# Attention jobs moved ahead of the features, one relu given to VectorE, and two more W2 chunks in three passes

## The chip, the cores and the metric

One core of one Trainium2 chip runs the whole program. The metric is the device time of one execution in microseconds (us): the median of several runs.

## What is computed

The input x has 32 sequences of 256 rows of 128 channels: 8192 rows, float32. Three residual layers follow one another:

```python
x = x + 0.5 * ffn(layernorm(x))      # experts: one clean weight set, seven times one perturbed set
x = x + attention(layernorm(x))
x = x + 0.5 * ffn(layernorm(x))
```

The feed-forward layer mixes eight experts, `gelu(x @ W1 + b1) @ W2 + b2` each, with a softmax router on the rows normalised once more, with 512 hidden channels. Expert 0 has the given weights, the other seven share one perturbed copy, so two weight sets are multiplied and the router's probabilities are summed over the seven.

Attention is linear attention with 16 heads of 8 channels. Queries and keys of a head are mapped to 64 positive features; the scores are taken in chunks of causal form, summed with the values, and divided by the sum of the scores:

```python
qp = relu(einsum('bhtd,hdm->bhtm', q, proj)); kp = relu(einsum('bhtd,hdm->bhtm', k, proj))
aw = einsum('bhtm,bhsm->bhts', qp, kp) * causal
out = (aw @ v) / (aw.sum(-1) + 1e-6) @ Wout.T + bout     # what the reference's steps over chunks of 128 sum up to
```

## The kernel before

Rows are worked in 16 tiles (NT) of 512 (SUB = 4 groups of 128 rows); everything stays in SBUF between layers, and PSUM's eight banks are handed out by name. Each engine has its own program, one `block` function per engine, and the order of the work is written out by hand: semaphores count upwards, and a `wait_ge` holds everything behind it on that engine. Three stages follow one another: the first feed-forward layer (clean pass, then perturbed pass), attention (16 iterations of `attn_body`, i), and the last feed-forward layer (16 iterations of `ffn_body`).

**Attention on TensorE (PE)** (lines 1434 to 1562). An iteration has four steps, one for each group g of four heads. A step of PE is, in this order: a job of `jobs_before`; four feature matmuls of the next group (`features`, line 1454: both halves of the queries to banks 0 and 4, then both halves of the keys to banks 1 and 5; 64-row tiles of the array); a job of `jobs_behind`; the scores of this group (`scores`: the diagonal blocks of sequence b = 0 to banks 2 and 3, of b = 1 to banks 0 and 1, line 1471; then the blocks below the diagonal to banks 4 and 5, line 1482; 64-row tiles); and the product of the masked scores of the group before with the values (`context`, lines 1504 and 1507; 32-column tiles). The jobs are matmuls over the whole 128 x 128 array for the next tile: the projection to queries (step 0, behind) or to values (step 1, before) and keys (step 1, behind), the transposes of normalised rows (step 2, before), and the output projection of tile i - 2 (step 3, behind). All but the values' use bank 7, called X_BANK. `mm3` (lines 1253 to 1257) multiplies float32 in three passes of float32r: high by high, low by high, high by low.

The scores of b = 1 overwrite banks 0 and 1, and the cross blocks banks 4 and 5. So before b = 1 PE waits for the relus of banks 0 and 1, and before the cross blocks for all four:

```python
for b in range(NSEQ):
    if b == 1 and more:
        pe.wait_ge(feat_ready, 4 * (step + 1) + 2)
```

**ScalarE (ACT)** (line 516 on) takes the four relus of a step (line 526), in the order query 0, key 0, query 1, key 1; then by the step the high half of queries or keys (`qk_high`, L542), the copies of transposed rows (`rows_copied`, L425 and L556), the cross blocks' copies (L534) and the context's copy (L551). **VectorE (DVE)** (line 1132 on) masks the diagonal blocks (`diag_masked`, L1087, four a step), and takes the low halves of queries and keys (`qk_low`, L1120), the values (L1128), the residual sum of `attn_finished` (L1116), the reciprocals (L1104), the statistics of the next rows (`stats`) and their normalisation (`normalise`, line 898, four instructions (x - mean) * rstd). **GpSimd (POOL)** (line 713 on) adds the output bias, takes low halves (`rows_low`, L704), computes `rstd_pow` and multiplies context by reciprocal (`ctx_multiplied`). SP issues the DMAs that copy query and key parts into the stacks (L375) and place numerators and denominators (L382, L383).

**The last stage** (`ffn_body` on each engine): for eight chunks k (four of each weight set) PE makes the hidden chunk (`ffn_hidden`, mm3), ACT the gelu (L436), and PE the output product three chunks later (`ffn_output`, lines 1376 to 1390). A chunk in LOW_POOL or LOW_DVE is multiplied in three float32r passes (L1385 to L1387), for which ACT rounds a high half (L440) and POOL (L675) or DVE (L1033) subtracts the low half; the others are one float32 product (L1389, two instructions). Before the change, chunks 1, 3, 5 and 7 are of the first kind:

```python
HIGH_ACT, HIGH_DVE, LOW_POOL, LOW_DVE = (1, 3, 5, 7), (), (1, 7), (3, 5)
```

## Time and profile before

| | |
|---|---|
| median of three runs | 920.67 us (920.51 to 920.85) |
| the profiled execution: its own time | 918.93 us |
| the profiled execution: span from first to last instruction | 916.8 us |
| mean granted TensorE clock | 0.998 |
| busy: PE, DVE, ACT, POOL | 880.0, 642.4, 565.8, 436.1 us |
| first features of attention | 285.3 us |
| first hidden chunk of the last stage | 682.3 us |

The profile is one execution, seen by the hardware profiler. Times are counted from the start of the span. PE is TensorE's matmuls, PEld its weight loads, which overlap them. "L1471" is line 1471 of the kernel. In a timeline a row merges neighbouring instructions of one line; x counts instructions, and a float32 matmul counts as two. What stands in brackets is the idle time of that engine ahead of the row and what ended it. Tile names are those of the program; the last stage's hidden chunks live in the tiles called qf and its yT in kf, and qk_stack holds their high and low halves.

### The profile page before, as it was taken

Reading aid. Unit: us, or ns where it says so; the run is one execution under the profiler, and the core shown is the slowest. Engines: PE = TensorE matmul, PEld = TensorE weight load, DVE = VectorE, ACT = ScalarE, POOL = GpSimd, SP = SyncE. Lnnn points to the kernel's source line nnn. Section 1 sums busy time; section 2 is a strip of 40 time slices with the busy share of each in tenths; the row PEclk is TensorE's granted clock in tenths of the full one; section 3 lists DMA queues with packets and bytes.
Section 4 is the critical chain, followed back from the end, with each engine's and each line's share of the span. In section 5 each row is a group of like instructions: output and inputs, shape, how many; then the busy total and the mean of one; then the engine's idle time right before and its main releaser. Section 6 shows DMA issues by size and latency. Waiting matters only on the chain.

```text
span 916.8 us, 25115 instructions
## 1 busy us (share of the span) xinstructions
PE 880.0 (96%) x8434; PEld 621.9 (68%) x8434; DVE 642.4 (70%) x1962; ACT 565.8 (62%) x1043; POOL 436.1 (48%) x473
## 2 busy tenths in 40 slices
PE   1999999999999999999999999999999999999997
PEld 1555656566666777777777777777776666666665
DVE  6888888765567677777777777777758565665563
ACT  1565666554556666666666666666656767776775
POOL 8354433899931122212221222222118788788884
PEclk9999999999999999999999999999999999999999
DMA  8100000000003344443333334434400000000000
GB/s 213 35 0 11 0 0 0 1 0 0 0 0 93 99 112 117 116 114 99 97 98 98 97 106 114 106 100 115 116 36 24 11 23 19 15 23 11 23 23 24
DMA packets 46786, 52.53 MB, mean 57 GB/s; under 512 B 8032, under 2 KB 25952, under 8 KB 46752
## 3 DMA queue, kind: packets, MB, share of 16 engines
q1 hardware_dynamic: 44736, 51.60, 20.6%
q10 hardware_dynamic: 2016, 0.47, 0.2%
q8 instruction: 22, 0.36, 0.2%
q14 instruction: 12, 0.10, 0.0%
HBM read 5.58 MB, written 4.19 MB: 11 GB/s over the span
## 4 chain that ended last, share of the span: by engine, by line
PE 86%; DVE 5%; ACT 5%; issue 3%; POOL 1%; ACTq 0%; DVEq 0%; POOLq 0%
PE bank L1471 12%; PE bank L1255 7%; PE bank L1504 7%; PE bank L1257 6%; PE bank L1256 6%; PE bank L1482 6%; PE bank L1389 6%; PE bank L1329 6%; PE bank L1288 6%; PE bank L1454 4%; PE bank L1507 3%; PE bank L1250 3%; PE bank L1263 2%; PE bank L1437 2%; PE bank L1446 2%
## 5 line engine op out<-in xcount | busy, mean ns | idle before, releaser
L1087 DVE TENSOR_TENSOR aw<-bank,causal 128x512 f32<-128x512 f32 x256 | 160.6, 684 | 90.8 <-PE bank L1471 90.1
L1471 PE MATMUL bank<-qf,kf 64*128 64x128 f32 x2048 | 135.2, 279 | 3.9 <-ACT kf L526 2.6
L1471 PEld LDWEIGHTS bank<-qf,kf 64*128 64x128 f32 x2048 | 122.9, 188 | 22.5 <-ACT kf L526 6.9
L534 ACT COPY aw<-bank 128x512 f32<-128x512 f32 x128 | 68.7, 589 | 76.3 <-PE bank L1482 76.3
L526 ACT ACTIVATE qf<-bank 128x512 f32<-128x512 f32 x128 | 76.9, 601 | 50.8 <-PE bank L1454 50.8
L704 POOL TENSOR_TENSOR anTl<-xnT,anTh 128x512 fp32r<-128x512 f32 x14 | 18.0, 1287 | 186.8 <-ACT anTh L556 186.8
L685 POOL TENSOR_TENSOR ez<-two,z 128x32 f32<-128x32 f32 x16 | 87.3, 5456 | 8.1 <-DVE z L1050 8.1
L784 POOL TENSOR_TENSOR ez_all<-two,z_all 128x32 f32 x16 | 86.5, 5439 | 1.0 <-DVE z_all L977 1.0
L1504 PE MATMUL bank<-aw,v_aug 128*32 128x256 f32 x1024 | 80.2, 385 | 0.0
L526 ACT ACTIVATE kf<-bank 128x512 f32<-128x512 f32 x128 | 77.6, 606 | 0.0
L711 POOL TENSOR_TENSOR ctxnT<-ctxv,rden 128x512 f32<-128x512 f32 x15 | 19.3, 1286 | 110.0 <-DVE rden L1104 110.0
L1482 PE MATMUL bank<-qf,kf 64*128 64x128 f32 x1024 | 69.6, 275 | 0.0
L1288 PE MATMUL bank<-qf,w_clean 128*128 128x512 f32 x128 | 68.8, 622 | 0.0
L436 ACT ACTIVATE qf<-bank,b_clean 128x512 f32<-128x512 f32 x64 | 44.0, 688 | 38.6 <-PE bank L1257 38.5
L898 DVE TENSOR_SCALAR xn<-x_all,mean_var,rstd 128x128 f32 (+1 forms) x192 | 63.7, 377 | 0.2
L1482 PEld LDWEIGHTS bank<-qf,kf 64*128 64x128 f32 x1024 | 62.4, 188 | 0.2
L1329 PE MATMUL bank<-qf,w_perturbed 128*128 128x512 f32 x128 | 60.1, 592 | 0.0
L436 ACT ACTIVATE qf<-bank,b_perturbed 128x512 f32<-128x512 f32 x64 | 44.0, 688 | 25.2 <-PE bank L1257 25.1
L1104 DVE RECIPROCAL rden<-den 128x128 f32<-128x128 f32 x64 | 57.9, 928 | 0.7 <-DMA ctxv<-ctxT 0.7
L472 ACT ACTIVATE qf<-bank,b_perturbed 128x512 f32<-128x512 f32 x64 | 43.9, 687 | 22.5 <-PE bank L1257 21.1
L1255 PE MATMUL bank<-xnTh,w1h_perturbed 128*128 128x512 f32 x96 | 56.7, 591 | 0.7 <-issue 0.7
L920 DVE SCALAR_TENSOR_TENSOR x_all<-bank,prob,x_all 128x128 f32 (+1 forms) x128 | 36.0, 344 | 28.5 <-PE bank L1263 28.5
(222 smaller groups left out, 2076.7 us busy)
## 6 DMA issues: line engine op xcount, KB each, us to landing
qk_stack<-qk_high SPq DMA_DIRECT2D x128, 128.0 KB, 2.6
qk_stack<-qk_low SPq DMA_DIRECT2D x128, 128.0 KB, 2.6
den<-ctxT SPq DMA_DIRECT2D x32, 128.0 KB, 2.1
ctxv<-ctxT SPq DMA_DIRECT2D x32, 128.0 KB, 2.0
out_x<-x_all SPq DMA_DIRECT2D x16, 256.0 KB, 2.3
x_all<-in_L_attn_x SPq DMA_DIRECT2D x7, 512.0 KB, 7.1
w_clean<-in_L_ffn_W SPq DMA_DIRECT2D x2, 256.0 KB, 4.0
x_all<-in_L_attn_x SPq DMA_DIRECT2D x2, 256.0 KB, 6.0
```

The source lines that it names most:

```text
L436: nc.scalar.activation(hid[k % 4][:, :], H_BANK[k % 3][:, :], ACT.Gelu_apprx_tanh, bias=b1c[e][:, c:c + 1]).then_inc(hid_ready, 1)
L526: nc.scalar.activation(dst[2 * (g % 2) + y][:, :], src[y][:, :], ACT.Relu).then_inc(feat_ready, 1)
L534: nc.scalar.copy(aw[g % 2][:, :, e, :, P:S], CROSS_BANK[e][:, :].rearrange("p (b y t) -> p b y t", b=NSEQ, y=2)).then_inc(cross_ready, 1)
L685: nc.gpsimd.tensor_tensor(ez[:, :, :], two[:, :, :], z[:, :, :], ALU.pow).then_inc(ez_ready, 1)
L784: nc.gpsimd.tensor_tensor(ez_all[:, bass.ds(t * SUB, SUB), :], two[:, :, :], z_all[:, bass.ds(t * SUB, SUB), :], ALU.pow).then_inc(ez_read ...
L1087: V.tensor_tensor(blocks, DIAG_BANK[b][e][:, :].rearrange("p (y k t) -> p y k t", y=2, k=2), causal[:, :].unsqueeze(1).unsqueeze(1).to_bro ...
L1255: mm(dst, wh, high[:, :], start=True, stop=False)
L1288: mm(Y_BANK[0][:, :], w2[0][:, k, :], hid[k][:, :], start=(k == 0), stop=(k == FC - 1)).then_inc(hid_used, 1)
L1329: mm(PY_BANK[:, :], w2[1][:, k, :], hid[k][:, :], start=(k == 0), stop=(k == FC - 1)).then_inc(hid_used, 1)
L1471: last = mm(DIAG_BANK[b][e][:, at:at + P], k[rows, cols], q[rows, cols], start=True, stop=True)
L1482: last = mm(CROSS_BANK[e][:, at:at + P], k[rows, b * S:b * S + P], q[rows, b * S + P:(b + 1) * S], start=True, stop=True)
L1504: mm(C_BANK[rows, b * S:(b + 1) * S], keys, scored[:, 0:S], start=(y == 0 and b == 0), stop=False, tile_position=(0, j * VW), skip_group_c ...
```

## The change

1. PE: `jobs_before` and `jobs_behind` become `jobs`, and every job stands ahead of the features of its step. The job of step 1 is values, then keys.
2. The relu of key half 0 (bank 1) is DVE's (`key_features`, a `tensor_scalar` with max), with a semaphore of its own. ACT keeps query 0, query 1, key 1, in this order. PE's waits are split over the two semaphores.
3. The rows of the next tile are normalised by ACT (four Identity activations a tile, with scale rstd and bias -mean * rstd) in step 3 of the iteration before, and no longer by DVE in step 0. POOL computes the bias (`rows_shift`, two small instructions) behind `rstd_pow`, which stands ahead of `ctx_multiplied` now.
4. DVE: `attn_finished` goes behind the masks of step 3, `stats` from the end of step 3 to step 2, ahead of the reciprocals.
5. Last stage: chunks 2 and 6 are multiplied in three passes as well; ACT makes their high halves, DVE their low halves. ACT's casts stand behind the copies of logT and yT of the same k.

```diff
-        HIGH_ACT, HIGH_DVE, LOW_POOL, LOW_DVE = (1, 3, 5, 7), (), (1, 7), (3, 5)
+        HIGH_ACT, HIGH_DVE, LOW_POOL, LOW_DVE = (1, 2, 3, 5, 6, 7), (), (1, 7), (2, 3, 5, 6)
...
-                    if k in HIGH_ACT:
-                        act.wait_ge(hid_ready, K2 * t + k + 1)
-                        nc.scalar.copy(hidh[k % 4], hid[k % 4][:, :]).then_inc(high_act, 1)
                     if k == 1:
                         act.wait_ge(logT_psum, t + 1)
                         nc.scalar.copy(logT[:, :], L_BANK[:, 0:P]).then_inc(logT_ready, 1)
...
-                    if k == 5 and not last:
-                        xnT_copy(n + 1)
                     if k == 6:
                         act.wait_ge(hid_used, K2 * t + FC)
                         nc.scalar.activation(yT[0][:, :], Y_BANK[0][:, :], ACT.Identity,
                                              bias=b2c[0][:, 0:1]).then_inc(y_ready, 1)
+                    if k in HIGH_ACT:
+                        act.wait_ge(hid_ready, K2 * t + k + 1)
+                        nc.scalar.copy(hidh[k % 4], hid[k % 4][:, :]).then_inc(high_act, 1)
+                    if k == 5 and not last:
+                        xnT_copy(n + 1)
...
             def features(i, g, first):
-                for y in range(2):
-                    for a, (src, dst) in enumerate(((Q_BANK, qf), (KEY_BANK, kf))):
-
-                        act.wait_ge(feat_psum, 4 * (GROUPS * i + g) + 2 * (a + 1))
-                        if y == 0 and a == 0 and not (first and g < 2):
-
-                            act.wait_ge(cross_psum, 2 * (GROUPS * i + g - 1))
-                        if first and g == 0 and y == 1 and a == 1:
-                            act.wait_ge(ytok_psum, 2 * NT)
-                        nc.scalar.activation(dst[2 * (g % 2) + y][:, :], src[y][:, :], ACT.Relu).then_inc(feat_ready, 1)
+
+                for a, y in ((0, 0), (0, 1), (1, 1)):
+                    src, dst = ((Q_BANK, qf), (KEY_BANK, kf))[a]
+                    act.wait_ge(feat_psum, 4 * (GROUPS * i + g) + 2 * (a + 1))
+                    if y == 0 and not (first and g < 2):
+                        act.wait_ge(cross_psum, 2 * (GROUPS * i + g - 1))
+                    if first and g == 0 and a == 1:
+                        act.wait_ge(ytok_psum, 2 * NT)
+                    nc.scalar.activation(dst[2 * (g % 2) + y][:, :], src[y][:, :], ACT.Relu).then_inc(feat_ready, 1)
+
+            def normalise(n, tile):
+
+                act.wait_ge(shift_ready, n - NT - 1)
+                act.wait_ge(xnT_psum, n)
+                for g in range(SUB):
+                    last = nc.scalar.activation(xn[:, g, :], x[:, bass.ds(tile * SUB + g, 1), :], ACT.Identity,
+                                                bias=shift[:, g:g + 1], scale=rstd[:, g:g + 1])
+                last.then_inc(xn_ready, 1)
...
                     elif not last:
                         features(i + 1, 0, False)
+                    if first and g == 1:
+                        normalise(NT + 2, 2)
                     if g == 2 and not last:
                         rows_copied(i + NT + 2, xnTh if before_last else anTh)
+                    if g == 3 and not (before_last or last):
+                        normalise(i + NT + 3, after)
                     if g < 2 and not last:
                         qk_high(i + 1, g)
                     cross_copied(i, g, first)
...
+            def rows_shift(n):
+
+                pool.wait_ge(rstd_ready, n + 1)
+                step = Steps(pool, shift_step, n - NT - 1)
+                step(nc.gpsimd.tensor_tensor(mean_rstd[:, :], mv[:, :, 0], rstd[:, :], ALU.mult))
+                nc.gpsimd.tensor_tensor(shift[:, :], zeros[:, :], mean_rstd[:, :], ALU.subtract).then_inc(shift_ready, 1)
...
                     rows_low(i + NT + 2, *((xnTh, xnTl) if before_last else (anTh, anTl)))
+                if not (before_last or last):
+                    pool.wait_ge(xn_ready, i + NT + 3)
+                    rstd_pow(i + NT + 3)
+                    rows_shift(i + NT + 3)
                 if not first:
                     ctx_multiplied(i - 1, second)
-                if not (before_last or last):
-                    rstd_pow(i + NT + 3)
...
+            def key_features(i, g, first):
+
+                dve.wait_ge(feat_psum, 4 * (GROUPS * i + g + 1))
+                if not (first and g < 2):
+                    dve.wait_ge(cross_psum, 2 * (GROUPS * i + g - 1))
+                V.tensor_scalar(kf[2 * (g % 2)][:, :], KEY_BANK[0][:, :], 0.0, None, ALU.max).then_inc(key_ready, 1)
+
+            def attn_body(i, par, after, first=False, second=False, before_last=False, last=False):
 
                 for g in range(GROUPS):
                     if g == 1 and not last:
                         values(i + 1, 1 - par)
-                    if g == 3 and not (first or second):
-                        attn_finished(i - 2, i - 2)
+                    if g < 3:
+                        key_features(i, g + 1, first)
+                    elif not last:
+                        key_features(i + 1, 0, False)
                     diag_masked(i, g, first)
                     if g < 2 and not last:
                         qk_low(i + 1, g)
-                    if g == 0 and not last:
-                        dve.wait_ge(xnT_psum, i + NT + 2)
-                        normalise(i + NT + 2, following)
+                    if g == 3 and not (first or second):
+                        attn_finished(i - 2, i - 2)
+                    if g == 2 and not (before_last or last):
+                        dve.wait_ge(shift_ready, i + 1)
+                        stats(i + NT + 3, after)
                     if not first:
...
-                    if g == 3 and not (before_last or last):
-                        stats(i + NT + 3, after)
...
-                pe.wait_ge(feat_ready, 4 * (step + 1))
+                pe.wait_ge(feat_ready, 3 * (step + 1))
+                pe.wait_ge(key_ready, step + 1)
                 for b in range(NSEQ):
                     if b == 1 and more:
-                        pe.wait_ge(feat_ready, 4 * (step + 1) + 2)
+                        pe.wait_ge(feat_ready, 3 * (step + 1) + 1)
+                        pe.wait_ge(key_ready, step + 2)
...
                 if more:
-                    pe.wait_ge(feat_ready, 4 * (step + 2))
...
-            def jobs_before(i, g, last):
-
-                if g == 1 and not last:
-                    pe.wait_ge(diag_ready, 4 * (GROUPS * i + g - 1) + 1)
-                    v_projected(i + 1)
-                if g == 2 and not last:
-                    pe.wait_ge(qk_low_ready, 2 * (i + 2))
-                    xn_transposed(i + NT + 2)
-
-            def jobs_behind(i, g, first, second, last):
+            def jobs(i, g, first, second, last):
 
                 if g == 0 and not last:
                     pe.wait_ge(xnT_split, i + NT + 2)
@@ -1526,8 +1558,13 @@
                         pe.wait_ge(attn_added, i - 1)
                     qk_projected(i + 1, 0)
                 if g == 1 and not last:
+                    pe.wait_ge(diag_ready, 4 * (GROUPS * i + g - 1) + 1)
+                    v_projected(i + 1)
                     pe.wait_ge(qk_low_ready, 2 * (i + 1) + 1)
                     qk_projected(i + 1, 1)
+                if g == 2 and not last:
+                    pe.wait_ge(qk_low_ready, 2 * (i + 2))
+                    xn_transposed(i + NT + 2)
...
             def attn_body(i, par, first=False, second=False, last=False):
                 for g in range(GROUPS):
                     step = GROUPS * i + g
-                    jobs_before(i, g, last)
+                    jobs(i, g, first, second, last)
 
                     if first and g == 0:
-                        pe.wait_ge(feat_ready, 4)
+                        pe.wait_ge(feat_ready, 3)
+                        pe.wait_ge(key_ready, 1)
...
                         features(i, g + 1)
                     elif not last:
                         features(i + 1, 0)
-                    jobs_behind(i, g, first, second, last)
```

The loops' `following` argument goes; the first iteration's rows (tile 2) are normalised by ACT in step 1, their shift is computed by POOL ahead of attention. DVE takes the first key relu, `key_features(0, 0, True)`, behind the last sum of the first layer.

## Rows read from the trace of the kernel before

**Rows 1.** Page, part 4: the chain that ended last, shares by engine.

```profile
PE 86%; DVE 5%; ACT 5%; issue 3%; POOL 1%; ACTq 0%; DVEq 0%; POOLq 0%
```

**Rows 2.** One attention iteration: busy us (instructions) of PE, PEld, DVE, ACT, POOL; PEclk; DMA.

```profile
438.00:462.90 24.90, 24.65 (x363) 19.36 (x362) 18.24 (x37) 15.92 (x31) 4.99 (x6) 1.00 0.39 105
```

**Rows 3.** Timeline of PE, steps 1 to 3: start, us, instructions (count) [idle before].

```profile
443.98 0.72 PE L1454 MATMUL bank<-qk_stack,proj_parts 64*128 64x512 f32 x4
444.63 0.50 PE L1255 MATMUL bank<-anTh,wqk_h 128*128 128x512 f32 x1
...
445.52 2.06 PE L1471 MATMUL bank<-qf,kf 64*128 64x128 f32 x32
447.41 1.06 PE L1482 MATMUL bank<-qf,kf 64*128 64x128 f32 x16
448.40 0.64 PE L1504 MATMUL bank<-aw,v_aug 128*32 128x256 f32 x8
...
449.99 0.65 PE L1250 MATMUL bank<-ident,xn 128*128 128x128 f32 x4
450.57 0.73 PE L1454 MATMUL bank<-qk_stack,proj_parts 64*128 64x512 f32 x4
451.14 1.05 PE L1471 MATMUL bank<-qf,kf 64*128 64x128 f32 x16
452.36 1.16 PE L1471 MATMUL bank<-qf,kf 64*128 64x128 f32 x16 [0.16 <-ACT kf L526]
453.35 1.15 PE L1482 MATMUL bank<-qf,kf 64*128 64x128 f32 x16
454.43 0.64 PE L1504 MATMUL bank<-aw,v_aug 128*32 128x256 f32 x8
...
455.87 0.73 PE L1454 MATMUL bank<-qk_stack,proj_parts 64*128 64x512 f32 x4
...
461.93 0.73 PE L1454 MATMUL bank<-qk_stack,proj_parts 64*128 64x512 f32 x4
```

**Rows 4.** Timeline of ACT in step 2: the four relus.

```profile
451.22 0.60 ACT L526 ACTIVATE qf<-bank 128x512 f32<-128x512 f32 x1 [1.64 <-PE bank L1454]
451.71 0.59 ACT L526 ACTIVATE kf<-bank 128x512 f32<-128x512 f32 x1
...
452.67 0.62 ACT L526 ACTIVATE kf<-bank 128x512 f32<-128x512 f32 x1
```

**Rows 5.** Timeline of DVE in step 2: the masks, two reciprocals.

```profile
452.23 2.61 DVE L1087 TENSOR_TENSOR aw<-bank,causal 128x512 f32<-128x512 f32 x4 [1.51 <-PE bank L1471]
454.76 1.75 DVE L1104 RECIPROCAL rden<-den 128x128 f32<-128x128 f32 x2
```

**Rows 6.** Groups by line and shape: busy us, mean ns of one | idle before, in all.

```profile
L1087 DVE TENSOR_TENSOR aw<-bank,causal 128x512 f32<-128x512 f32 x256 | 160.6, 684 | 90.8 <-PE bank L1471 90.1
...
L908 DVE CAST anTh<-xnT 128x512 fp32r<-128x512 f32 x10 | 4.2, 421 | 0.8 <-ACT xnT L425 0.8
```

**Rows 7.** Timeline of PE at the start of attention.

```profile
288.10 1.05 PE L1454 MATMUL bank<-qk_stack,proj_parts 64*128 64x512 f32 x4 [1.29 <-ACT kf L526]
```

**Rows 8.** One microsecond at the start of attention, columns as in rows 2.

```profile
289.00:290.00 1.00, 1.00 (x4) 0.82 (x3) 0.00 (x0) 1.00 (x3) 0.52 (x1) 0.50 0.66 191
```

**Rows 9.** One iteration of the last stage, columns as in rows 2.

```profile
761.60:775.70 14.10, 14.01 (x67) 9.52 (x66) 8.39 (x34) 10.02 (x17) 11.50 (x10) 1.00 0.07 19
```

**Rows 10.** Timeline of PE in the last stage: chunk 2, hidden 6, chunk 3.

```profile
778.05 1.02 PE L1389 MATMUL bank<-qf,w_clean 128*128 128x512 f32 x2
...
779.15 0.39 PE L1256 MATMUL bank<-xnTl,w1h_perturbed 128*128 128x512 f32 x1
...
779.61 0.39 PE L1385 MATMUL bank<-qk_stack,w2h_clean 128*128 128x512 f32 x1
...
780.31 0.40 PE L1255 MATMUL bank<-xnTh,w1h_perturbed 128*128 128x512 f32 x1
```

**Rows 11.** Timeline of DVE in the last stage: the low half of chunk 3.

```profile
777.46 0.68 DVE L1033 TENSOR_TENSOR qk_stack<-qf,qk_stack 128x512 fp32r<-128x512 f32 x1
```

More of the change, by code:

```diff
@@ L556, in rows_copied, with attn_body @@
                 nc.scalar.copy(high[:, :], X_BANK[:, :]).then_inc(xnTh_step, 1)
-            def attn_body(i, first=False, second=False, before_last=False, last=False):
+            def attn_body(i, after, first=False, second=False, before_last=False, last=False):
                 for g in range(GROUPS):
@@ L600, in _ @@
             features(0, 0, True)
-            attn_body(0, first=True)
-            attn_body(1, second=True)
+            attn_body(0, 3, first=True)
+            attn_body(1, 4, second=True)
             with act.Fori(2, NT - 2) as i:
-                attn_body(i)
-            attn_body(NT - 2, before_last=True)
-            attn_body(NT - 1, last=True)
+                attn_body(i, (i + 3) % NT)
+            attn_body(NT - 2, None, before_last=True)
+            attn_body(NT - 1, None, last=True)
             ffn_body(NT, 2 * NT, first=True)
@@ L1130, in values @@
                                 ALU.add).then_inc(v_ready, 1)
-            def attn_body(i, par, following, after, first=False, second=False, before_last=False, last=False):
+            def key_features(i, g, first):
[4 more added lines that the diff above has]
+            def attn_body(i, par, after, first=False, second=False, before_last=False, last=False):
                 for g in range(GROUPS):
@@ L1212, in _ @@
             add_perturbed(NT - 1)
-            attn_body(0, 0, 2, 3, first=True)
-            attn_body(1, 1, 3, 4, second=True)
+            key_features(0, 0, True)
+            attn_body(0, 0, 3, first=True)
+            attn_body(1, 1, 4, second=True)
             with dve.Fori(2, NT - 2, 2) as i:
-                attn_body(i, 0, (i + 2) % NT, (i + 3) % NT)
-                attn_body(i + 1, 1, (i + 3) % NT, (i + 4) % NT)
-            attn_body(NT - 2, 0, 0, None, before_last=True)
-            attn_body(NT - 1, 1, None, None, last=True)
+                attn_body(i, 0, (i + 3) % NT)
+                attn_body(i + 1, 1, (i + 4) % NT)
+            attn_body(NT - 2, 0, None, before_last=True)
+            attn_body(NT - 1, 1, None, last=True)
             ffn_body(0, 1, 0, first=True)
```

10 lines of the change are left out of this document (added).

## The prediction

> **What bounds the kernel.** I read the chain that ended last first: 86% of it is PE [rows 1]. So a change is worth what it takes out of PE's own sequence or out of PE's waits. Next the busy times by stage. An attention iteration lasts 24.90 us, three in a row alike to the hundredth, and PE is busy in 24.65 of them; DVE is at 18.24 and ACT at 15.92 [rows 2]. An iteration of the last stage lasts 14.1 us, with PE at 14.01, ACT at 10.02 and DVE at 8.39 [rows 9]. "Busy" hides the losses that matter, as a matmul's time overlaps its neighbour's. The third view, PE's timeline, shows them as distances between starts [rows 3]. From features to features, step 1 takes 6.59 us, step 2 5.30 and step 3 6.06; step 0 has the remaining 6.95.
>
> Three losses are in these rows. **The relus in step 2.** Its features are followed by the scores at once. The scores of b = 0 start 0.57 us after the features; those of b = 1 overwrite banks 0 and 1 and start only after the second relu, at 452.36, where that relu ended at 451.71 + 0.59 = 452.30 [rows 3, 4]. The 32 diagonal instructions take 2.21 us (451.14 to 453.35), against 1.89 in step 1 (445.52 to 447.41). Step 1's number holds about 0.10 for the entry from a job, which step 2 doesn't pay (the first half of step 2 runs for 0.90: 1.05 less the overlap of its last matmul, see below), so the wait costs 0.42. The cross blocks then take 1.08 against 0.99, since the fourth relu ends at 453.29: 0.09 more. **The transposes of step 2.** The context of step 1 lasts 1.59 us to the transposes, that of step 2 1.44 to the features: 0.15 of waiting for the low half of the keys. **Changes of the array's tiling.** Features and scores use 64-row tiles, jobs the whole array. Features cost 0.65 us ahead of a job and 0.57 ahead of scores, and scores 0.10 more behind a job: a job between them costs 0.18 beyond its work. A job of three passes costs 0.89 there (444.63 to 445.52), while three passes inside a run of full-array work cost 0.70 [rows 3, 10].
>
> **Jobs in front.** PE's work stays, in another order. In steps 0, 1 and 3 scores follow features directly: 3 x 0.18. In step 1 the keys' job also joins the values' job, 0.89 becomes 0.70: 0.19. Sum 0.73 an iteration. The transposes' wait goes too, 0.15: the keys' job stands a scores-time earlier, their high and low halves are done while the step runs. The Trainium skill, TensorEngine Tiling (Array Packing), Key Properties, says that changing the tiling mode, not merely the tile, drains the array; the rows agree, at 0.18 a removed pair.
>
> Each job's waits move ahead of the features. Step 0's queries' job uses X_BANK and so waits for `attn_finished`, which now comes behind the masks of step 3. Masks start 1.66 us after the features (452.23 - 450.57) and last 2.48 where PE isn't late, so that sum ends at about 4.8; a step's features, scores and context take 4.78 us plus the new wait. It is covered by some 0.1 to 0.2, and if the cover is gone it costs its lateness, tenths at most. `projected` and the transposes find their inputs over 1 us early. SP's queue keeps its order, and its stack DMAs start earlier by as much as the keys.
>
> **The relus, now in every step.** The jobs behind had covered them in three steps; now all four are like step 2, with the key's on DVE. Price: the four features end 0.73 after their start [rows 3]. DVE wakes 0.04 after a matmul (the first half of the scores ends at 451.14 + 1.05, the mask starts at 452.23) [rows 3, 5]; I take twice that, 0.08. The relu itself, 512 values from PSUM, isn't in the trace. Its bounds are the 0.42 us of the cast from SBUF and the 0.68 of the mask's product out of PSUM [rows 6]; I take 0.68, as it also reads PSUM. PE goes on 0.06 behind the end. That is 1.55 after the features; a dense PE would need it at 1.36 (0.57 + 0.90, less the 0.11 by which a weight load precedes its matmul). Loss 0.19, bounds 0 (0.73 + 0.04 + 0.42 + 0.06 = 1.25) and 0.51 (all that step 2 pays now). The query relu on ACT ends earlier, at 1.25 (0.65 + 0.60) [rows 4]; the third one of ACT ends at about 2.2, as the cross blocks ask for it at 2.3.
>
> The Trainium skill, VectorE: DVE Perf Modes, Why PSUM operands drop a tier, says that a PSUM operand in float32 keeps VectorE at one element a cycle. By that rule 0.42 is out of reach, which rows 6 agree with as far as they go; with 0.42 the loss of 0.19 would be nothing.
>
> DVE must be there in time. It gains 4 x 0.68 and loses the normalisation, four instructions in 1.10 us (this and the statistics' 1.2 are of the same timeline, not among the rows): 18.24 + 2.72 - 1.10 = 19.9 of some 24.3. Step 2 is the tight one: masks until 4.1, statistics 1.2, two reciprocals 1.75 [rows 5], so free at 7.0, when the next key relu wants it at 6.9. I add 0.05. ACT drops four relus (0.48 each in a row) and takes four small activations in step 3, at most 1.8 us, behind its relus at 2.2: the cross copies start at 3.75 to 4.0 and end at 5.1, still ahead of the next features, at 5.9 with the job in front. POOL's new chain (statistics at 5.3, two microseconds of small instructions) is ready about 0.8 before ACT asks. These three are costed at nothing; uncovered, each costs PE its own lateness.
>
> **Sum of an iteration:** -0.42 - 0.09 - 0.15 - 0.73 + 4 x 0.19 + 0.05 = -0.58, so 24.3. Fifteen such iterations: -8.7. The last, with no jobs, gains 3 x 0.32 = 1.0. At the start PE idles 1.29 us for relus [rows 7], and a microsecond later the granted clock is 0.50, the 1.2 GHz level [rows 8]. The queries' job, 0.89 at the high level, now fills part of that idle time: about 1.5, bounds 0 (DVE's first key relu comes later than ACT's did) and 3 (the idle time and as much again for work at the low level); less 0.4 for ACT's normalisation once in step 1. Attention: -10.8.
>
> **Last stage.** A float32 chunk costs 1.10 - 0.23 = 0.87 (778.05 to 779.15, which holds one pass of 0.23), a three-pass chunk 0.70 (779.61 to 780.31) [rows 10]. Two chunks x 0.17 x 16 = -5.4. ACT gets 2 x 0.62 and DVE 2 x 0.69 an iteration, to 11.3 and 9.8 of 13.8. What could be late is the low half of chunk 3, which waits for that of chunk 2 and the steps between: it now ends at 778.14 [rows 11], about 0.4 later after the change, while PE asks at 779.3. Chunk 6's is wanted only two outputs into the next iteration.
>
> **Total:** -16.2 from 918.93, the profiled execution's own time, is 902.7. The median lies 1.74 above that execution: forecast 904.5.
>
> **The rivals.**
> - **Attention's new wait eats its gain (slower).** PE loses more per step than 0.19, because DVE, with 19.9 us of work, reaches key half 0 late, step after step. Without that term the change gives 15 x 1.39 + 1.5 + 1.1 + 5.4 = 28.9; over 64 steps the break-even is 0.45 a step. At step 2's present 0.51 it is 64 x 0.51 - 28.9 = +3.7: 924.4. For it: step 2 pays just this today. Against: then the second of ACT's relus set it, 0.25 us later than DVE should be.
> - **The relu hides.** DVE needs nearer 0.42: the loss is nothing, another 15 x 0.81 and 0.6: 891.7. Against: rows 6 for a PSUM source.
> - **The tiling changes don't pay.** The drain shows up elsewhere (a job ahead of features instead of behind): 0.73 x 15 = 11 is lost, 915.5. Against: the transposes already stand in front of step 2 and its scores show no penalty.
> - **The last stage gains nothing**, as PE waits at chunk 2 or 6 for a low half: 909.9. A wait of 0.34 an iteration does it.
>
> **Numbers.** Forecast 0.52 (its own range 899 to 910), relu hides 0.12, last stage nothing 0.11, tiling doesn't pay 0.12, partial mixtures beyond these 0.05 below and above, slower 0.08. The range that leaves out 2 in 10 is 893 to 916: it cuts the slower case and part of the hidden relu. Faster by over 0.2% (1.8 us, about what a measurement of this kernel tells from no change) 0.91, within it 0.02, slower 0.07.
>
> **What the profile after should show.** Right if: features to features takes about 6.8, 5.55, 6.1 and 5.85 us in steps 0 to 3; scores start 0.57 behind the features everywhere; a `tensor_scalar` of 0.6 to 0.7 us stands in DVE ahead of the masks; PE's gap before b = 1 names key and DVE and is under 0.3; the last stage's iteration is 13.75 us and L1389 has half its instructions. Wrong if the gap before b = 1 nears 0.5, if features wait for cross copies or X_BANK, or if PE stops ahead of chunk 3's or 6's product.

## The result and the profile after

The median fell from 920.59 us to **912.55 us**: ratio 0.9921, 95% interval 0.9907 to 0.9934: 0.8% faster, more than the 0.2% within which the prediction would have called it no change. The forecast was 904.5 in a range of 893 to 916: the direction held, the range held, and half of the gain did not come (8.0 us of 16.1). The profiled execution took 914.54 us with a span of 912.8, at the slow end of its four runs (911.27 to 914.54); against the span before, 916.8, that is 4.0 less. A single execution can be disturbed: of the six of a later run, with banks 0 and 1, one took 973.53 us at a granted clock of 0.855; the median given for that run, 902.99, counts it, the ratio does not (902.75 without it).

The busy times, one attention iteration and one iteration of the last stage, and two stretches at the start of attention (columns as in [rows 2]):

```profile
440.00:464.62 24.62, 24.53 (x364) 19.67 (x362) 19.83 (x37) 15.59 (x30) 5.43 (x7) 1.00 0.41 107
727.00:740.70 13.70, 13.62 (x68) 9.89 (x67) 10.56 (x38) 10.61 (x18) 11.63 (x10) 1.00 0.07 19
289.00:290.00 1.00, 0.43 (x4) 0.45 (x6) 0.47 (x1) 0.00 (x0) 0.82 (x5) 1.00 0.78 195
296.00:300.00 4.00, 2.96 (x11) 2.02 (x13) 1.44 (x3) 1.68 (x5) 0.00 (x0) 0.57 0.00 0
```

The load is what was forecast: DVE at 19.83 (19.9 forecast), ACT at 15.59. But the iteration fell only from 24.90 [rows 2] to 24.62, and PE is still busy in all but 0.09 of it. As in the kernel before, the loss has to be read in the distances between starts. PE's timeline after, steps 0 and 1, beside [rows 3]:

```profile
440.24 0.73 PE L1493 MATMUL bank<-qk_stack,proj_parts 64*128 64x512 f32 x4
440.81 2.23 PE L1512 MATMUL bank<-qf,kf 64*128 64x128 f32 x32
442.88 1.06 PE L1523 MATMUL bank<-qf,kf 64*128 64x128 f32 x16
443.87 0.64 PE L1545 MATMUL bank<-aw,v_aug 128*32 128x256 f32 x8
...
445.31 1.16 PE L1485 MATMUL bank<-wv_t,xnT 128*128 128x128 f32 x8
446.22 0.47 PE L1294 MATMUL bank<-anTh,wqk_h 128*128 128x512 f32 x1
...
447.09 0.74 PE L1493 MATMUL bank<-qk_stack,proj_parts 64*128 64x512 f32 x4
447.67 2.24 PE L1512 MATMUL bank<-qf,kf 64*128 64x128 f32 x32
449.74 1.06 PE L1523 MATMUL bank<-qf,kf 64*128 64x128 f32 x16
```

The order is the forecast one: jobs, features, scores 0.57 us behind them (440.24 to 440.81), cross blocks, context. The diagonal scores take 2.07 us from their start to that of the cross blocks (440.81 to 442.88; 447.67 to 449.74 again). Without a wait, two halves of 1.05 less 0.16 of overlap each make 1.79. So a step loses **0.28 us, not 0.19**. DVE's timeline in the same step shows why:

```profile
441.14 0.69 DVE L1167 TENSOR_SCALAR kf<-bank 128x512 f32<-128x512 f32 x1 [1.26 <-PE bank L1493]
441.99 2.48 DVE L1117 TENSOR_TENSOR aw<-bank,causal 128x512 f32<-128x512 f32 x4 [0.16 <-PE bank L1512]
```

The relu lasts 0.69, as taken. But it starts 0.90 after the features' start, which is 0.17 behind the modelled end of the fourth matmul (0.73), where I had allowed 0.08. (The 0.16 in the row of the masks is something else: VectorE idle until the first sixteen scores are done.) The page of the profile sums the waits over all 64 steps: the weight loads of the diagonal scores sat idle for 20.5 us, half of it put down to this relu.

```profile
L1512 PEld LDWEIGHTS bank<-qf,kf 64*128 64x128 f32 x2048 | 131.1, 189 | 20.5 <-DVE kf L1167 10.2
L1167 DVE TENSOR_SCALAR kf<-bank 128x512 f32<-128x512 f32 x64 | 44.1, 690 | 52.2 <-PE bank L1493 51.4
```

Where the rest went is seen when the span is cut at events that both kernels have (first and last features, the first and last transpose of logits in the last stage):

| stretch | before | after | difference |
|---|---|---|---|
| start to the first features | 285.31 | 286.20 | +0.90 |
| iteration 0 of attention | 22.07 | 25.09 | +3.02 |
| all other attention, to the last features | 364.27 | 359.78 | -4.49 |
| last features to the first logits | 15.53 | 16.02 | +0.49 |
| first to last logits (15 periods) | 212.29 | 207.84 | -4.45 |
| from there to the end | 17.38 | 17.88 | +0.50 |

The first row is no part of the change: it precedes attention, where the kernels of this study differ by two small POOL instructions and a memset at most, and in their profiled executions the first features stand between 284.9 and 287.9.

**The start of attention.** Timeline of ACT, then PE, in iteration 0:

```profile
295.52 0.69 ACT L556 ACTIVATE qk_high<-bank,bqk_sb 128x512 fp32r<-128x512 f32 x1 [3.83 <-DMA qk_stack<-qk_low]
...
297.04 0.79 PE L1294 MATMUL bank<-anTh,wqk_h 128*128 128x512 f32 x1 [2.73 <-DVE qk_low L1150]
```

The next tile's `qk_high` may not overwrite its source before the first tile's stack transfers have landed. The keys' job waits for its low half, and now stands ahead of the features. So the whole of step 1 waits: PE is idle for 2.73 us, where before it had features and scores to do. At 289 us, where [rows 8] had PE full and the clock at 0.50, the clock is still at 1.00 and PE busy in 0.43 of a microsecond; the low level comes later. From 296 to 300 the mean granted clock is 0.57 (both windows are above), and the 1.2 GHz level lasts 6.8 us in this execution, where it lasted 3.4 us before.

**Two edges.** By an edge I mean an iteration at the start or the end of attention, where a job is missing. The key relu comes late there where DVE's step is over-full: behind two reciprocals in step 3 of iteration 1, and in the last iteration behind one that itself waits for a transfer.

```profile
335.00 1.73 DVE L1134 RECIPROCAL rden<-den 128x128 f32<-128x128 f32 x2
...
336.65 0.63 DVE L1167 TENSOR_SCALAR kf<-bank 128x512 f32<-128x512 f32 x1
...
337.43 1.16 PE L1512 MATMUL bank<-qf,kf 64*128 64x128 f32 x16 [1.00 <-DVE kf L1167]
...
672.23 0.95 DVE L1134 RECIPROCAL rden<-den 128x128 f32<-128x128 f32 x1 [2.08 <-DMA ctxv<-ctxT]
...
673.10 0.63 DVE L1167 TENSOR_SCALAR kf<-bank 128x512 f32<-128x512 f32 x1
...
673.87 1.16 PE L1512 MATMUL bank<-qf,kf 64*128 64x128 f32 x16 [1.18 <-DVE kf L1167]
```

**The last stage.** A period is 13.69 against 14.09. Its first one went the other way, 15.11 to 16.07. PE in the first period, where three waits stand that later periods don't have (the kernel before has only the last of them there, 0.40 long), and an undisturbed three-pass chunk (694.64 to 695.33, 0.69):

```profile
690.79 0.47 PE L1424 MATMUL bank<-qk_stack,w2h_clean 128*128 128x512 f32 x1 [0.28 <-POOL qk_stack L693]
...
692.76 0.66 PE L1289 MATMUL bank<-ident,xn 128*128 128x128 f32 x4 [0.34 <-DVE x_all L1146]
...
694.64 0.39 PE L1424 MATMUL bank<-qk_stack,w2h_clean 128*128 128x512 f32 x1
...
695.33 0.39 PE L1294 MATMUL bank<-xnTh,w1h_perturbed 128*128 128x512 f32 x1
...
696.88 1.13 PE L1476 MATMUL bank<-wout_p,ctxnT 128*128 128x128 f32 x8 [0.70 <-DVE ctxnT L1140]
```

Near the end of the kernel, PE waits once more for POOL's low half, 0.66 us.

### The profile page after: what moved, and what is told of

Read it like the earlier page. It is cut to its first block, busy times and chain, and to the rows that moved or that the text cites. A ratio compares the mean times of both kernels' runs of the same rounds, so it can differ in the third digit from the quotient of the medians.

```text
span 912.8 us, 25681 instructions
## 1 busy us (share of the span) xinstructions
PE 873.9 (96%) x8466; PEld 634.6 (70%) x8466; DVE 699.2 (77%) x1998; ACT 568.7 (62%) x1071; POOL 445.9 (49%) x504
## 4 chain that ended last, share of the span: by engine, by line
PE 85%; DVE 5%; ACT 4%; issue 2%; POOL 2%; SPq 1%; DMA 1%; POOLq 0%; DVEq 0%; ACTq 0%
PE bank L1512 14%; PE bank L1294 7%; PE bank L1545 7%; PE bank L1296 6%; PE bank L1295 6%; PE bank L1523 6%; PE bank L1327 6%; PE bank L1368 6%; PE bank L1493 4%; PE bank L1548 3%; PE bank L1428 3%; PE bank L1289 3%; PE bank L1424 2%; PE bank L1426 2%; PE bank L1425 2%
## 5 line engine op out<-in xcount | busy, mean ns | idle before, releaser
L1512 PE MATMUL bank<-qf,kf 64*128 64x128 f32 x2048 | 143.1, 280 | 3.4 <-DVE kf L1167 2.2
L1512 PEld LDWEIGHTS bank<-qf,kf 64*128 64x128 f32 x2048 | 131.1, 189 | 20.5 <-DVE kf L1167 10.2
L531 ACT ACTIVATE qf<-bank 128x512 f32<-128x512 f32 x128 | 69.4, 594 | 84.5 <-PE bank L1493 84.5
L703 POOL TENSOR_TENSOR ez<-two,z 128x32 f32<-128x32 f32 x16 | 93.3, 5834 | 8.0 <-DVE z L1080 8.0
L1167 DVE TENSOR_SCALAR kf<-bank 128x512 f32<-128x512 f32 x64 | 44.1, 690 | 52.2 <-PE bank L1493 51.4
L1523 PE MATMUL bank<-qf,kf 64*128 64x128 f32 x1024 | 68.4, 272 | 0.0
L442 ACT ACTIVATE qf<-bank,b_clean 128x512 f32<-128x512 f32 x64 | 44.1, 689 | 31.4 <-PE bank L1296 31.4
L1063 DVE TENSOR_TENSOR qk_stack<-qf,qk_stack 128x512 fp32r<-128x512 f32 x64 | 45.0, 703 | 24.1 <-ACT qk_stack L457 23.6
L1523 PEld LDWEIGHTS bank<-qf,kf 64*128 64x128 f32 x1024 | 63.2, 189 | 0.0
L674 POOL TENSOR_TENSOR var_eps<-mean_var,eps_tile 128x4 f32<-128x4 f32 x48 | 9.8, 204 | 103.7 <-DVE mean_var L877 103.7
L457 ACT CAST qk_stack<-qf 128x512 fp32r<-128x512 f32 x96 | 59.4, 618 | 1.6
L478 ACT ACTIVATE qf<-bank,b_perturbed 128x512 f32<-128x512 f32 x64 | 44.0, 689 | 22.2 <-PE bank L1296 20.9
L478 ACT ACTIVATE qf<-bank,b_clean 128x512 f32<-128x512 f32 x64 | 44.0, 687 | 19.0 <-PE bank L1296 17.4
```

Source lines behind the costliest of these rows:

```text
L478: nc.scalar.activation(hid[k][:, :], H_BANK[k % (3 if e else 2)][:, :], ACT.Gelu_apprx_tanh, bias=b1c[e][:, k:k + 1]).then_inc(hid_ready, 1)
L531: nc.scalar.activation(dst[2 * (g % 2) + y][:, :], src[y][:, :], ACT.Relu).then_inc(feat_ready, 1)
L703: nc.gpsimd.tensor_tensor(ez[:, :, :], two[:, :, :], z[:, :, :], ALU.pow).then_inc(ez_ready, 1)
L1512: last = mm(DIAG_BANK[b][e][:, at:at + P], k[rows, cols], q[rows, cols], start=True, stop=True)
L1523: last = mm(CROSS_BANK[e][:, at:at + P], k[rows, b * S:b * S + P], q[rows, b * S + P:(b + 1) * S], start=True, stop=True)
```

## The experiments

Every ratio is against the kernel before, run beside it on the same chip (median 919.4 to 920.7 there). "Distances" are those from the features of a step to the next ones, for steps 0 to 3. In the changed kernel they are 6.85, 5.65, 6.15 and 5.97, where the prediction had 6.8, 5.55, 6.1 and 5.85.

### 1. The parts alone

**Jobs in front, relus left on ScalarE.**

```
-                    jobs_before(i, g, last)
+                    jobs(i, g, first, second, last)
...
-                    jobs_behind(i, g, first, second, last)
```

> The kernel before with the jobs in front of the features and nothing else; all four relus stay with ScalarE. Theory A (my sum of parts: tiling changes 0.73 and the transposes' wait 0.15 are gained, but the relu wait of 0.51, that step 2 pays before, is now paid by all four steps): 24.90 - 0.88 + 3 x 0.51 = 25.55 us an iteration, some +10 us in all, and about 2 to 3 more if iteration 0 loses what it lost with the whole change: 930 to 934. Theory B (the order alone carries the gain and the relu wait is small or was hidden): 24.0 an iteration, 905 to 910. Theory C (the tiling changes pay nothing): 24.90 - 0.15 + 1.53 = 26.3, 940.

Measured: 928.82 us, ratio 1.0086 (1.0073 to 1.0099), and an iteration of 25.55 to the hundredth of theory A. Step 0 of it, in PE's timeline:

```profile
443.00 0.73 PE L1454 MATMUL bank<-qk_stack,proj_parts 64*128 64x512 f32 x4
443.57 1.06 PE L1471 MATMUL bank<-qf,kf 64*128 64x128 f32 x16
444.79 1.16 PE L1471 MATMUL bank<-qf,kf 64*128 64x128 f32 x16 [0.16 <-ACT kf L526]
445.78 1.15 PE L1482 MATMUL bank<-qf,kf 64*128 64x128 f32 x16
```

These are the distances of step 2 in [rows 3], now in another step: 2.21 us for the diagonal scores and 1.08 for the cross blocks. The iteration confirms both sides of the account as a sum, the 0.88 gained and the 0.51 paid three more times. The total is off: +8.2 us by the medians, where +10 to +13 was expected. The new order alone makes the kernel slower.

**Key relu on VectorE, jobs left behind.**

```
-                for y in range(2):
-                    for a, (src, dst) in enumerate(((Q_BANK, qf), (KEY_BANK, kf))):
+                for a, y in ((0, 0), (0, 1), (1, 1)):
...
+                V.tensor_scalar(kf[2 * (g % 2)][:, :], KEY_BANK[0][:, :], 0.0, None, ALU.max).then_inc(key_ready, 1)
```

> The kernel before with key half 0's relu on VectorE and nothing else; jobs stay behind the features, normalisation stays on VectorE. Theory A (my parts): only step 2 has an open relu wait; its 0.51 becomes 0.28 (what a step shows after the whole change), so 24.7 an iteration and -3 us in all, about 917. Rival: VectorE, at 18.24 + 2.76 = 21.0 us of 24.7, comes late for masks or relus in steps 0 and 3 (normalisation, attn_finished, statistics and a reciprocal stand there): the gain is eaten or worse, 920 to 930.

Measured: 916.04, ratio 0.9953 (0.9941 to 0.9966), 24.69 an iteration: theory A. Only step 2 changed, from 5.30 to 5.06. With VectorE at 20.8 us of work the relu does come late in one step, 1.43 us behind the features' start and not 0.90, but the keys' job behind the features covers it.

**Both, without the moves of normalisation, statistics and `attn_finished`.** The last stage is that of the kernel before.

> Jobs in front and the key relu on VectorE, but the normalisation stays on VectorE in step 0 and attn_finished and the statistics where they were; the last stage is untouched. Theory A (VectorE has slack enough, the moves to ScalarE bought little): 24.6 to 24.8 an iteration as with the whole change, so 917 to 920 (the whole change less the last stage's 6). Rival (the moves are needed, VectorE's 21.0 us of work make it late for the key relu in the steps where it does other things first): 25.3 or more an iteration, 926 to 935.

Measured: 914.67, ratio 0.9945 (0.9932 to 0.9958); iteration 24.62, distances 6.85, 5.65, 6.15, 5.96: the same as the whole change to 0.01, with DVE at 20.83 us in it. So the moves to ScalarE and POOL buy nothing in a steady iteration. The total is 2 us under the expected 917 to 920. In this execution iteration 0 took 21.37 and not 25.09:

```profile
293.52 0.69 ACT L542 ACTIVATE qk_high<-bank,bqk_sb 128x512 fp32r<-128x512 f32 x1 [2.69 <-DMA qk_stack<-qk_low]
...
295.05 0.51 PE L1267 MATMUL bank<-anTh,wqk_h 128*128 128x512 f32 x1 [1.58 <-DVE qk_low L1120]
```

The same wait stands there, 1.58 us long, and the granted clock stayed at 2.4 GHz.

**The last stage alone** (ACT's casts stand behind its copies, as in the change).

```
-= (1, 3, 5, 7), (), (1, 7), (3, 5)
+= (1, 2, 3, 5, 6, 7), (), (1, 7), (2, 3, 5, 6)
```

> The kernel before with the last stage's change alone (six W2 chunks of eight in three passes). Theory A (the parts add up): -0.40 us an iteration times 16, less 1.0 for the first one, as the whole change showed: -5 to -6 us, 915. Rival (the first iteration's loss and the tail's are of the new stage and grow without the rest of the change, or the gain rests on how attention ends): -3 us or less.

Measured: 916.61, ratio 0.9959 (0.9946 to 0.9972), -4.0 us by the medians; the expected 5 to 6 was too much. The period is 13.74 (-0.35, the forecast's own figure), 14 times -4.9, and its first one 16.21, +1.10: so the first period's loss belongs to the chunks, not to attention.

**All but the moves.** The jobs, the relu and the chunks.

> The change without its moves of normalisation, statistics and attn_finished: jobs in front, key relu on VectorE, three-pass chunks. Theory A (those moves buy nothing in a steady iteration, 24.62 with and without, and cost iteration 0 up to 3.7 us and iteration 1 to 2 one): 914.7 - 4.0 = 910.7, some 1 to 2 us faster than the whole change. Rival (run alone, jobs and relu profited from a start without a low clock, by chance): 912.5, the same as the whole change.

Measured: 911.66, ratio 0.9917 (0.9894 to 0.9939). That is 0.9 below the whole change's median, but the two intervals overlap: whether the moves cost or gain anything in the whole time is not settled. In a steady iteration, 24.62 in both, they gain nothing.

### 2. The wait behind the features

**Query halves in banks 0 and 1.** VectorE takes the second matmul's relu, for which it waits for two matmuls; before it took the third's and waited for all four. So both banks that b = 1 overwrites are the first two written. Waiting for three of the four instead would hardly have gained anything: by their modelled ends the third and the fourth finish within 0.01 us of each other.

```
-        Q_BANK, KEY_BANK = [bk[0], bk[4]], [bk[1], bk[5]]
+        Q_BANK, KEY_BANK = [bk[0], bk[1]], [bk[4], bk[5]]
...
-                for a, y in ((0, 0), (0, 1), (1, 1)):
+                for a, y in ((0, 0), (1, 0), (1, 1)):
...
-                dve.wait_ge(feat_psum, 4 * (GROUPS * i + g + 1))
+                dve.wait_ge(feat_psum, 4 * (GROUPS * i + g) + 2)
...
-                V.tensor_scalar(kf[2 * (g % 2)][:, :], KEY_BANK[0][:, :], 0.0, None, ALU.max).then_inc(key_ready, 1)
+                V.tensor_scalar(qf[2 * (g % 2) + 1][:, :], Q_BANK[1][:, :], 0.0, None, ALU.max).then_inc(key_ready, 1)
```

> The kernel after, with query half 0 and 1 in banks 0 and 1, so that the scores of b = 1 wait for the relus of the first two feature matmuls instead of the first and third; VectorE takes query half 1, which ends about 0.50 us after the features' start instead of 0.73. Theory A (the 0.28 us that the diagonal scores lose in every step is the wait for VectorE's relu, which starts 0.23 too late and lasts 0.69): the relu ends near 1.30, PE is dense, the 32 diagonal instructions take 1.79 and a step without a job 4.8 instead of 5.06; 64 times some 0.25, so 23.6 us an iteration and 895 to 898. Rival 1 (the 0.28 is a cost of PE's own order): steps stay 5.06 and the time 912. Rival 2 (with dense steps another wait opens, ScalarE's cross copies or the masks): 24.0 to 24.3, 903 to 908.

Measured: 902.99, ratio 0.9799 (0.9761 to 0.9837). Distances 6.62, 5.52, 5.92, 5.99; iteration 24.05. Step 2 and then step 3 of it, PE and DVE:

```profile
447.35 0.73 PE L1493 MATMUL bank<-qk_stack,proj_parts 64*128 64x512 f32 x4
...
447.92 1.99 PE L1512 MATMUL bank<-qf,kf 64*128 64x128 f32 x32
...
448.01 0.69 DVE L1167 TENSOR_SCALAR qf<-bank 128x512 f32<-128x512 f32 x1 [0.51 <-PE bank L1493]
...
449.75 1.06 PE L1523 MATMUL bank<-qf,kf 64*128 64x128 f32 x16
...
452.61 1.73 DVE L1134 RECIPROCAL rden<-den 128x128 f32<-128x128 f32 x2
...
453.26 0.74 PE L1493 MATMUL bank<-qk_stack,proj_parts 64*128 64x512 f32 x4
453.84 2.26 PE L1512 MATMUL bank<-qf,kf 64*128 64x128 f32 x32
...
454.26 0.63 DVE L1167 TENSOR_SCALAR qf<-bank 128x512 f32<-128x512 f32 x1
...
455.93 1.06 PE L1523 MATMUL bank<-qf,kf 64*128 64x128 f32 x16
```

The relu starts 0.66 behind the features instead of 0.90, and the diagonal scores take 1.83 instead of 2.07. So the wait for the relu was the loss (theory A for three steps of four): 0.24 of the 0.28 us is gone, and a relu whose end PE can use 1.41 behind the features (0.66 + 0.69 + 0.06) is still 0.05 later than the 1.36 at which a dense PE wants it. In step 1 only 0.13 arrives in the distance, as the transposes now start 0.10 later behind the context (1.54 us after its start, 1.44 in the changed kernel): the low half of the keys ends at 446.63, 0.14 before them. The fourth, behind `projected`, still takes 2.09: DVE is free only at 454.26, since statistics and two reciprocals stand ahead of the relu. That is rival 2, a next wait, within the 24.0 to 24.3 that it had named.

**One reciprocal moved from step 2 to step 3, besides.**

```
                         if g == 2:
-                            ctx_reciprocal(i - 1, (1, 2))
+                            ctx_reciprocal(i - 1, (1,))
                         if g == 3:
-                            ctx_reciprocal(i - 1, (3,))
+                            ctx_reciprocal(i - 1, (2, 3))
```

> The run with query halves in banks 0 and 1, and besides one reciprocal of every iteration moved from VectorE's step 2 to its step 3. In that run three steps of four are dense (4.82 and job), the fourth keeps a gap of about 0.3 us behind its features, whose relu stands in VectorE's order behind statistics and two reciprocals (6.2 us of work in a step of 5.5). Theory A (that order is the cause): the gap goes, 24.05 becomes 23.8 an iteration, -3.5 us against that run: about 899.5. Rival (the later third reciprocal delays POOL's context product and so PE's projected job, or the gap is not VectorE's): no gain, 903 or more.

Measured: 901.35, ratio 0.9793 (0.9775 to 0.9810); iteration 23.81, step 3's distance 5.75: theory A for the gap. The total missed it by 2 us; the same move in the last iteration delays the way out of attention (first features of iteration 15 to the first logits: 31.7 us against 29.3).

**The same with normalisation on VectorE.**

> As the run with banks 0 and 1 and the moved reciprocal, but normalisation stays with VectorE in step 0 and attn_finished ahead of the masks of step 3. VectorE then has 21.0 us of work in an iteration of 23.8. Theory A (order matters, not load: step 3 holds key relu 0.69, attn_finished 0.7, masks 2.5 and two reciprocals 1.86 = 5.75 of 5.9 us): 23.8 an iteration, 897 to 900. Rival (at this load ScalarE's normalisation is what the change needed it for; masks behind attn_finished hold up the context of step 3): 24.3 or more, 906 and up.

Measured: 902.83, ratio 0.9811 (0.9794 to 0.9828); iteration 23.78, DVE at 20.85 us in it. With 1 us more work on DVE the iteration is as long: the order of its work mattered, and this much load did not. The total missed the expected 897 to 900 by 3 us: in the profiled execution the first features stand 1.6 us later than in the run above, and once, in iteration 3, PE waited 1.62 us for the values behind a slow normalisation.

### 3. The edges

**Iteration 0's keys' job behind the features again** (`if not first:` around it in `jobs`, and the job itself behind `features` for `first and g == 1`).

> The kernel after, with iteration 0's keys' job behind the features of step 1 again, as before the change; all other iterations as after. Theory A (the job ahead of the features makes them wait for the low half of the queries, whose bank is held until tile 0's stack transfers land): iteration 0 falls from 25.1 to about 22.5, -1.5 to -3 us, part of it by a shorter stretch at the 0.50 clock. Rival (the transfers' wait is passed on to the next step anyway): within 1 us of after.

Measured: 912.64, ratio 0.9907 (0.9870 to 0.9943). Iteration 0 fell to 23.27 in the profiled execution, but the median didn't move. The features of step 1 then waited in their turn, PE idle for 2.06 us: the rival, the wait is passed on.

**Reciprocals of iteration 1 and of the last moved to later steps.**

> The kernel after, with VectorE's reciprocals of iteration 1 moved one from step 2 to step 3, and those of the last iteration from steps 1 to 3 one step later (none in step 1, so that the key relu doesn't stand behind a reciprocal that waits for a transfer). Theory A (these two places are where the key relu comes late): PE's idle 1.00 us between iterations 1 and 2 and 1.18 us in the last iteration go, -2 us. Rival (the reciprocals come late for the context instead, at the end of attention): less than 0.5 us gained.

Measured: 911.32, ratio 0.9886 (0.9847 to 0.9925). The distance of step 3 in iteration 1 fell from 6.94 to 6.12, the way from the last features to the first logits from 16.02 to 15.47: 1.4 of the expected 2, in the profiled execution.

**All three edits together.**

> The kernel after with the three edits of the runs beside it together (query halves in banks 0 and 1, iteration 0's keys' job behind, reciprocals moved at both ends). If they act on different waits they add up: about 891 to 894. If the clock's low stretch at the start is set by something else, 894 to 897.

Measured: 902.88, ratio 0.9793 (0.9755 to 0.9831). That is the first of them alone (902.99): the edges did not add up, and the expected 891 to 894 was wrong, most of it because the iteration stayed at 24.05.

**The version that stands.** Banks 0 and 1, the reciprocal moved in all iterations but the last.

> The run with banks 0 and 1 and the moved reciprocal, but the last attention iteration keeps the order of the kernel after (reciprocals 1 and 2 in step 2). Theory A (the two-microsecond loss between the last features and the last stage in that run came from its last iteration's reciprocals, 31.7 us from the first features of iteration 15 to the first z against 29.3 without the move): 899 to 900. Rival (that loss came from the start of the last stage): 901.4, the same.

Measured: **899.69 us**, ratio 0.9774 (0.9757 to 0.9791): 2.3% faster than the kernel before and about 13 us faster than the change as made. The way from the first features of iteration 15 to the first logits took 30.4 us, where it had taken 31.7 with the reciprocal moved there too: theory A.

## Why the prediction was right in direction and too large

**Removed waits and tiling changes (-0.42, -0.09, -0.15, -0.73): right as a sum.** The run with the jobs in front alone gives 24.90 - 0.88 + 3 x 0.51 = 25.55, and 25.55 was measured. The rival that the tiling changes don't pay (26.3 there) falls. The Trainium skill, TensorEngine Tiling (Array Packing), Key Properties, says that a change of the tiling mode drains the array. The trace agrees with it as far as the 0.73 us an iteration goes; no run separates such a drain from another cost of a job between features and scores.

**The relu wait in every step (4 x 0.19): the step that failed.** It is 0.28. The relu's own 0.68 was right (0.69). What was short is the time from the modelled end of the features to DVE's start, taken as 0.08 and measured at 0.16 to 0.17. I had doubled the 0.04 by which the masks follow the scores. Relus follow the features later than that, in the kernel before as well. The first two features of step 2 there end 0.15 before the relu at 451.22 in [rows 4]; the first sixteen scores of step 2 in the changed kernel end 0.03 before the masks:

```profile
450.57 0.50 PE L1454 MATMUL bank<-qk_stack,proj_parts 64*128 64x512 f32 x2
...
453.32 1.06 PE L1512 MATMUL bank<-qf,kf 64*128 64x128 f32 x16
...
454.41 2.48 DVE L1117 TENSOR_TENSOR aw<-bank,causal 128x512 f32<-128x512 f32 x4
```

So the price stood in the prediction's own rows: its 0.65 for ScalarE's relu holds it. It goes with the loop. Iterations 2 to 13 run in a loop of the program; 0, 1, 14 and 15 are written out. In the written-out ones a relu starts only 0.07 behind the features' end, on ScalarE (before and after) and on VectorE, which is what I had allowed. Iteration 1 after the change, its step 0:

```profile
317.25 0.73 PE L1493 MATMUL bank<-qk_stack,proj_parts 64*128 64x512 f32 x4
317.82 2.23 PE L1512 MATMUL bank<-qf,kf 64*128 64x128 f32 x32
...
318.05 0.69 DVE L1167 TENSOR_SCALAR kf<-bank 128x512 f32<-128x512 f32 x1 [2.61 <-PE bank L1493]
...
319.85 1.09 PE L1523 MATMUL bank<-qf,kf 64*128 64x128 f32 x16
```

Even there the diagonal scores take 2.03 and lose 0.24, as PE's next weight load starts 0.12 behind the relu's end (0.05 in the loop, where I had taken 0.06). Why the loop and the written-out code differ in these handovers is not shown, and no run changed it. The 0.09 times four is 0.36 an iteration; less the 0.05 of late DVE that didn't come, 0.31 x 14 = 4.3 us of the miss.

The Trainium skill, Perfetto Trace Analysis, Tensor Engine Instruction (MATMUL, LD_WEIGHTS), says why a matmul's end is a poor place to count from: the profiler estimates it, and the semaphore goes out only once PSUM has acknowledged the writes. The trace agrees: engines that wait for a matmul start 0.03 to 0.17 behind that end. The Trainium skill, VectorE: DVE Perf Modes, Why PSUM operands drop a tier, says that a float32 operand in PSUM keeps VectorE at one element a cycle. The trace agrees: 0.69 for the relu, not 0.42.

**DVE in time: right in a steady iteration, wrong at two edges.** 1.00 and 1.18 us of PE's idle time. I had costed only steps with a job ahead of their features; step 3 of iteration 1 has none, and neither has any step of the last iteration, where DVE's order also holds a reciprocal that waits for a transfer. The last iteration still gained about the forecast 1.0 (1.44 to its last features, less 0.49 behind them).

**Start of attention (-1.1): wrong in sign, +3.0.** The step that failed is "The queries' job, 0.89 at the high level, now fills part of that idle time". It did: with the jobs in front alone, PE's idle time there fell from 1.29 [rows 7] to 0.59. But DVE's first key relu comes later than ACT's did, which the prediction had named as its lower bound: with that relu alone, the idle time rose to 1.86 and the second features stand 3.37 us behind the first, against 2.79 before. With both, as in the change, it is 1.16 and again 3.37. And I followed only the queries' job. The keys' job moved too, and stands one step later ahead of features that don't need it, behind a chain of transfers, ACT and DVE. In the nine profiled executions with that job in front (the changed kernel's and eight experiments') PE is idle there for 1.4 to 2.7 us; where it was moved back, the features waited themselves. A part of the +3.0 is the longer low stretch of the clock, and that part differs from run to run.

**Last stage (-5.4): right per period, -0.35 to -0.40 against -0.34.** Missed were its ends: +0.96 in the first period and +0.5 at the tail. PE waits there for POOL's low halves and for two of DVE's results; with the chunks alone it is +1.10 and +0.23. Why these are late at the ends and not in the middle was not tested. Alone the chunks gave -4.0 by the medians.

**The sum.** By spans the forecast was -16.2 and -4.0 came. Of the 12.2 between them the relu wait is 4.3 and the late relu of iteration 1 some 0.8 (forecast -9.1 for all attention behind iteration 0 and the way to the first logits, measured -4.0), the last stage's ends 1.5 (-5.4 against -3.9), iteration 0 is 4.7 (-1.1 and its own -0.58 against +3.0), and 0.9 came ahead of attention, by chance. The medians miss only 8.1. The first two and the last stage, 6.6 together, repeat from run to run, which leaves 1.5 for iteration 0 in a usual run; how that splits between the wait and the clock stays open, as moving the job back did not change the median. The slower rival named the right wait with too high a price and another reason: at 0.51 a step the gain would have gone, and 0.28 lies between it and the forecast; but it was not VectorE's load that made the relu late, as 20.83 us of work gave the same distances.

## What to carry to other kernels

When producers are placed directly ahead of consumers, take the hidden handover time (end of a matmul to the start of its reader) from rows of the same two instructions in the same loop, since it is paid in every step from then on; here 0.09 us a step took 0.36 of the 0.58 us that an iteration was to gain. Let the bank that is reused first be the one that is written first: that alone was worth more than the whole change. And follow a moved step through the first and the last iteration, where its cover is missing.

## What the runs showed of the hardware

A relu that waits for the 64x512 feature matmuls starts 0.14 to 0.18 us behind their modelled end in the iterations that run in a loop, and 0.07 behind it in those that are written out, on ScalarE and VectorE alike. The masks start 0.03 to 0.04 behind the 64x128 scores in both, but for step 0 in the loop, where it can be 0.13. VectorE's relu of 512 float32 values from PSUM lasts 0.69 us.

After PE sat idle at the start of attention, the granted clock was at the 1.2 GHz level for 3.4 us in some executions and 6.8 us in others, and not at all in two, where the idle time at the keys' job had been 1.43 and 1.58 us. In the others with that job in front it had been 2.37 to 2.73. But the kernel before fell to it too, at 288.33 us, behind 1.29 us of idle time [rows 7]: the length of one idle stretch does not order these cases. The start of the clock's high level in the first stage varies too, from 25.1 to 33.2 us in kernels that are alike up to there, and the first features stand later by up to 2.9 us: a difference of that size between two single executions says nothing about a change.
